# A fused vision-text kernel: the last stage's mixture of MLPs in a new order on every engine, and the recurrence's first groups prepared in other places

## The diff under test

In the last stage all four engines get new orders. TensorE's turn `i` now starts with the previous group's second layer 2 and ends with the first layers 0 and 1 of the next group; the two spreads of group `i - 1` stand further apart; the third layer is two functions, a shared part (with the biases) at the end of a turn and a weighed part early in a later one. ScalarE, VectorE and GpSimd follow: the second product with the weights, the scaling of the norm, `low`, and steps 0 and 1 of the gate lie in other turns. At the start of the recurrence the moments of groups 3, 4 and 5 and their roots come earlier, the columns of group 2 and its neighbours change places with keys and values of group 1, and `settled` goes from 4 to 6, so that groups 4 and 5 wait for their own sums alone. The matrix products, sums and copies are the same ones.

```diff
-        self.settled = 4 if phase == "t" else 3
+        self.settled = 6 if phase == "t" else 3
...
-        def steps(i, p, meanwhile=None):
+        def steps(i, p, meanwhile=None, late=None):
...
             accumulate(i, 2)
+            if late:
+                late()
             choose(i + 2, 0, 1, 2, 3, 4, 5)
             weigh(i, p, 3)
             accumulate(i, 3)
...
     def left_first_to_tensor(pe):
 
         pe.wait_ge(s_xt, NG)
-
-    def left_to_tensor(pe):
-
         pe.wait_ge(s_raw, NG)
         pe.wait_ge(s_v, NG)
+
+    def left_to_tensor(pe):
+
         pe.wait_ge(s_er, NG)
...
-        def third(g, p):
-            if not exists(g):
-                return
-            pe.wait_ge(s_z, 2 * g + 2)
+        def third_shared(g, p):
+            if not exists(g):
+                return
             pe.wait_ge(s_a2, 3 * g + 3)
+            pe.wait_ge(gate.s_wt, g + 1)
 
             wait(pe, s_yt, g)
             for s in range(2):
                 cols = slice(s * (N // 2), (s + 1) * (N // 2))
-                out = bank[YB][s * D:(s + 1) * D, 0:N // 2]
-                nc.tensor.matmul(out, w3[:, 0, :], h2[:, p, 0, cols], start=True, stop=False)
+                nc.tensor.matmul(bank[YB][s * D:(s + 1) * D, 0:N // 2], w3[:, 0, :], h2[:, p, 0, cols], start=True, stop=False)
             for s in range(2):
                 cols = slice(s * (N // 2), (s + 1) * (N // 2))
-                out = bank[YB][s * D:(s + 1) * D, 0:N // 2]
                 for m, w in enumerate((k.hi["fb3"], k.lo["fb3"])):
-                    nc.tensor.matmul(out, w[:, :], gate.wt[:, p, cols], start=False, stop=False)
+                    nc.tensor.matmul(bank[YB][s * D:(s + 1) * D, 0:N // 2], w[:, :], gate.wt[:, p, cols], start=False,
+                                     stop=False)
+
+        def third_weighed(g, p):
+            if not exists(g):
+                return
+            pe.wait_ge(s_z, 2 * g + 2)
...
         def steps(i, p):
             q = 1 - p
-            first(i, p, 0)
-            first(i, p, 1)
-            third(i - 2, p)
+            second(i - 1, q, 2)
             first(i, p, 2)
-            second(i, p, 0)
-            first(i, p, 3)
+            third_weighed(i - 2, p)
             if exists(i - 1):
 
                 wait(pe, n.added, i - 2)
                 gate.turn(pe, i - 1, bank[TB_])
+            first(i, p, 3)
             if exists(i + 1):
 
                 wait(pe, gate.s_dve, gate.OPS * i + 1)
                 n.turn_by_halves(pe, i + 1, q, bank[XB])
+            second(i, p, 0)
+            spread(i - 1, q, 0)
             first(i, p, 4)
-            spread(i - 1, q, 0)
+            turn_outputs(i - 2, p)
             second(i, p, 1)
-            spread(i - 1, q, 1)
-            turn_outputs(i - 2, p)
-            second(i, p, 2)
             if exists(i + 1):
                 pe.wait_ge(s_xt, i + 2)
                 gate.multiply(pe, i + 1, xt[:, q, :], bank[XB])
+            first(i + 1, q, 0)
+            spread(i - 1, q, 1)
+            first(i + 1, q, 1)
+            third_shared(i - 1, q)
...
         def steps(i, p):
             q = 1 - p
-            first(i, p, 0)
             if exists(i):
                 gate.exponentiate(act, i)
+            first(i, p, 2)
+            if exists(i - 1):
+
+                wait(act, s_y, i - 2)
+                gate.place(act, i - 1, q, k.columns(TB_))
             if exists(i - 2):
                 act.wait_ge(s_y, i - 1)
 
                 wait(act, s_ytr, i - 3)
                 nc.scalar.activation(yt[:, p, 0:N // 2], bank[YB][:, 0:N // 2], ACT.Identity, bias=k.c("sb3")).then_inc(s_yt, 1)
-            first(i, p, 2)
-            second(i, p, 0)
-            if exists(i - 1):
-
-                wait(act, s_y, i - 2)
-                gate.place(act, i - 1, q, k.columns(TB_))
             if exists(i + 1):
...
                 nc.scalar.activation(columns_of(xt[:, q, 0:N]), k.columns(XB), ACT.Copy).then_inc(s_xt, 1)
             first(i, p, 4)
+            second(i, p, 0)
             second(i, p, 1)
-            second(i, p, 2)
             if exists(i):
                 gate.tanh(act, i)
+            first(i + 1, q, 0)
             n.high_by_scalar(act, i + 2, p)
+            second(i, p, 2)
...
         def steps(i, p):
+            n.low(pool, i + 1, 1 - p)
             n.root(pool, i + 2, p)
             if exists(i):
                 gate.weigh(pool, i)
-            n.low(pool, i + 2, p)
...
         def steps(i, p):
             q = 1 - p
-            choose(i, 0)
+            weigh(i - 2, p, 1)
+            n.scale(dve, i + 1, q)
+            choose(i, 2)
             first(i, p, 1)
-            choose(i, 1)
-            n.stats(dve, i + 2, p, (0, 1))
-            choose(i, 2)
-            n.stats(dve, i + 2, p, (2,))
-            choose(i, 3)
-            n.stats(dve, i + 2, p, (3,))
-            choose(i, 4)
+            n.stats(dve, i + 2, p)
             n.aggregate(dve, i + 2, p, (0,))
-            choose(i, 5, 6)
+            choose(i, 3, 4)
             first(i, p, 3)
-            choose(i, 7, 8)
             n.aggregate(dve, i + 2, p, (1,))
-            choose(i, 9)
+            choose(i, 5)
+            n.aggregate(dve, i + 2, p, (2,))
+            choose(i, 6, 7, 8, 9)
             weigh(i - 1, q, 0)
-            choose(i, 10, 11)
-            n.aggregate(dve, i + 2, p, (2,))
-            n.centre(dve, i + 2, p)
-            choose(i, 12)
-            weigh(i - 1, q, 1)
-            choose(i, 13)
+            choose(i, 10, 11, 12)
             if exists(i - 2):
                 dve.wait_ge(s_ytr, i - 1)
                 out = bank[TB_][0:T, 0:GB * D].rearrange("p (b s e) -> p s b e", b=2, s=2)
                 h = k.H[:, group(i - 2), :].rearrange("p (s b) e -> p s b e", s=2)
                 nc.vector.tensor_tensor(h, h, out, ALU.add).then_inc(n.added, 1)
+            choose(i, 13)
+            n.centre(dve, i + 2, p)
             choose(i, 14)
-            n.scale(dve, i + 2, p)
-
-        return steps
+            choose(i + 1, 0, 1)
+
+        return steps, choose
...
             e(NG - 1, 1, meanwhile)
             mixing.left_to_tensor[1](pe)
             receptances(0, 0)
+            columns(2, 0)
+            e(NG, 0)
             keys_values(1, 1)
-            e(NG, 0)
             mixing.left_to_tensor[2](pe)
             sums(0, 0)
-            columns(2, 0)
             mixing.left_to_tensor[3](pe)
             pipeline(pe, t, 0, 2, NG - 6, NG - 3)
             pe.wait_ge(em.s_low, em.ALL_LOW)
...
             columns(1, 1)
+            normalise(2, 0)
             exp_keys(0, 0)
             copy_values(0, 0)
             exp_receptances(0, 0)
-            normalise(2, 0)
+            normalise(3, 1)
+            columns(2, 0)
             exp_keys(1, 1)
             copy_values(1, 1)
-            normalise(3, 1)
-            columns(2, 0)
             normalise(4, 0)
             copy_values(2, 0)
             e(NG, 0)
...
             root(2, 0)
             root(3, 1)
             low(2, 0)
+            root(4, 0)
             multiply(0, 0)
             low(3, 1)
-            root(4, 0)
             multiply(1, 1)
             e(NG, 0)
             pipeline(pool, t, 0, 2, NG - 6, NG - 3)
...
             moments(2, 0, range(3))
-            moments(3, 1, (0, 1))
-            e(NG - 1, 1)
+            moments(3, 1, range(3))
+            e(NG - 1, 1, late=lambda: moments(4, 0, range(3)))
             clip(0, 0)
-            moments(3, 1, (2,))
+            moments(5, 1, (0, 1))
             e(NG, 0)
-            moments(4, 0, range(3))
             clip(1, 1)
-            moments(5, 1, (0, 1))
             pipeline(dve, t, 0, 2, NG - 6, NG - 3, unroll=8)
             dve.wait_ge(em.s_mix, em.ALL_MIXED)
             t(NG - 2, 0)
-            m(-1, 1)
             t(NG - 1, 1)
+            m_choose(0, 0, 1)
             m(0, 0)
             t(NG, 0)
             pipeline(dve, m, 1, 4, NG - 4, NG + 1)
```

More of the change, by code:

```diff
@@ L1950, in spread @@
             last.then_inc(s_wb, 1)
-        def third(g, p):
+        def third_shared(g, p):
+            if not exists(g):
+                return
+            pe.wait_ge(s_a2, 3 * g + 3)
+            pe.wait_ge(gate.s_wt, g + 1)
+            wait(pe, s_yt, g)
+            for s in range(2):
+                cols = slice(s * (N // 2), (s + 1) * (N // 2))
+                nc.tensor.matmul(bank[YB][s * D:(s + 1) * D, 0:N // 2], w3[:, 0, :], h2[:, p, 0, cols], start=True, stop=False)
+            for s in range(2):
+                cols = slice(s * (N // 2), (s + 1) * (N // 2))
+                for m, w in enumerate((k.hi["fb3"], k.lo["fb3"])):
+                    nc.tensor.matmul(bank[YB][s * D:(s + 1) * D, 0:N // 2], w[:, :], gate.wt[:, p, cols], start=False,
+                                     stop=False)
+        def third_weighed(g, p):
             if not exists(g):
@@ L1955, in third @@
             pe.wait_ge(s_z, 2 * g + 2)
[L1956 to L1960, removed]
```

(9 more changed lines are left out.)

## The computation

```python
h = concat([patchify(x) @ W.T + b, txt], axis=1)              # (128, 93, 64)
h = h + window_attention(layernorm(h))
h = h + top2_of_8_experts_gelu(layernorm(h))
# third: a recurrence over the 93 tokens, per sequence
xk, xv, xr = token_shift_mix(layernorm(h))                     # three mixes of x[t] and x[t-1]
kk = exp(clip(xk @ Wk, -60, 30)); v = xv @ Wv; r = xr @ Wr
h = h + (sigmoid(r) * einsum('tu,buc->btc', W, kk * v) / cumsum(kk)) @ Wo
# fourth: x = layernorm(h)
shared = (relu(relu(x @ sW1 + sb1) @ sW2 + sb2)) @ sW3 + sb3   # 64 -> 64 -> 128 -> 64
expert = [(relu(relu(x @ eW1[e] + eb1[e]) @ eW2[e] + eb2[e])) @ eW3[e] + eb3[e] for e in range(4)]  # 64 -> 128 -> 64 -> 64
gates = softmax(x @ gW + gb); topv, topi = top_k(gates, 2); topw = softmax(topv)
h = h + shared + sum_over_top2(topw * expert[topi])
```

## Baseline

| what | value |
|---|---|
| measured time, median of 3 | 972.37 us (971.79 to 973.93) |
| the profiled execution's own time | 977.27 us |
| its span | 975.5 us |
| PE busy | 930.5 us (95%) |
| PE weight load busy | 727.9 us (75%) |
| DVE (VectorE) busy | 827.4 us (85%) |
| ACT (ScalarE) busy | 769.2 us (79%) |
| POOL (GpSimd) busy | 500.8 us (51%) |

### Its profile

One profiled execution on the slowest core, in us unless ns is written; L12 is line 12 of the kernel. 1 busy time (PEld: TensorE's weight loads), 2 busy tenths in 40 slices (PEclk: granted clock), 3 DMA queues, 4 the chain that ended last, 5 costly groups with the idle time before them and its releaser, 6 DMA issues.

```text
span 975.5 us, 39262 instructions
## 1 busy us (share of the span) xinstructions
PE 930.5 (95%) x12180; PEld 727.9 (75%) x12180; DVE 827.4 (85%) x3295; ACT 769.2 (79%) x1944; POOL 500.8 (51%) x1009
## 2 busy tenths in 40 slices
PE   5699999999989999999999999989999999999996
PEld 3367666666669999999999998878888566666664
DVE  2798999999968888888888878779999888888884
ACT  1688999999868788788887887869997777777773
POOL 2776778878732323323323333258886445444541
PEclk9699999999989999999999999979999999999997
DMA  6800000000012222222232222300000000000000
GB/s 218 282 7 10 3 2 1 0 0 0 2 33 66 66 77 81 63 63 64 69 84 69 63 63 66 83 16 1 0 0 2 7 18 16 14 13 16 16 15 18
DMA packets 18224, 41.21 MB, mean 42 GB/s; under 512 B 5217, under 2 KB 8961, under 8 KB 17614
## 3 DMA queue, kind: packets, MB, share of 16 engines
q1 hardware_dynamic: 18152, 40.31, 14.2%
HBM read 36.34 MB, written 3.43 MB: 41 GB/s over the span
## 4 chain that ended last, share of the span: by engine, by line
PE 59%; ACT 4%; DVE 4%; issue 4%; POOL 1%; DVEq 1%; ACTq 0%; POOLq 0%
PE bank L1424 16%; PE bank L1404 16%; PE bank L1938 5%; PE bank L1917 3%; PE bank L1692 3%; PE bank L1667 3%; PE bank L1948 2%; PE bank L1704 2%; PE bank L1983 2%; ACT m_wt L1337 2%; PE bank L1188 2%; PE bank L1439 1%; ACT m_h L2023 1%; ACT m_h L2032 1%; PE bank L1680 1%
## 5 line engine op out<-in xcount | busy, mean ns | idle before, releaser
L1487 ACT ACTIVATE e_hidden<-bank,consts 128x372 f32<-128x372 f32 x512 | 264.0, 567 | 70.3 <-PE bank L1404 68.4
L1424 PE MATMUL bank<-e_hidden,consts 128*64 128x186 f32 x2048 | 210.7, 321 | 0.1
L1404 PE MATMUL bank<-x_columns,w_hi 128*64 128x372 f16 x1024 | 170.7, 322 | 0.0
L1404 PE MATMUL bank<-x_columns,w_lo 128*64 128x372 f16 x1024 | 170.2, 321 | 0.0
L1424 PEld LDWEIGHTS bank<-e_hidden,consts 128*64 128x64 f32 x2048 | 156.5, 136 | 6.6 <-issue 0.7
L359 POOL TENSOR_TENSOR norm_parts<-normed,norm_parts 93x256 f16<-93x256 f32 x128 | 85.8, 671 | 138.2 <-DVE norm_parts L341 115.2
L271 POOL TENSOR_TENSOR var_eps<-variances,eps 93x4 f32<-93x4 f32 x96 | 37.5, 391 | 195.8 <-DVE variances L259 185.5
L1537 DVE SCALAR_TENSOR_TENSOR e_weighed<-bank,consts,e_weights 128x186 f32<-128x186 f32 x192 | 70.0, 406 | 40.1 <-PE bank L1424 36.2
L275 POOL TENSOR_TENSOR rstd<-var_eps,neghalf 93x4 f32<-93x4 f32 x96 | 99.4, 1035 | 7.5
L978 POOL TENSOR_TENSOR a_kmask<-a_k,consts 128x752 f32<-128x752 f32 x64 | 91.6, 1452 | 16.6 <-issue 6.6
L233 DVE BATCH_NORM_STATS2 stats<-residual 93x6 f32 (+1 forms) x512 | 83.9, 208 | 10.1 <-DMA residual<-tokens 9.7
(11 more groups left out here) (227 smaller groups left out, 2581.7 us busy)
## 6 DMA issues: line engine op xcount, KB each, us to landing
e_weights<-weights_by_expert SPq DMA_DIRECT2D x128, 186.0 KB, 3.6
pixels<-in_x SPq DMA_DIRECT2D x1, 3072.0 KB, 12.2
out<-residual SPq DMA_DIRECT2D x32, 93.0 KB
consts<-in_f SPq DMA_DIRECT2D x1, 2418.5 KB, 25.1
pixels<-in_x SPq DMA_DIRECT2D x2, 768.0 KB, 5.4
pixels<-in_x SPq DMA_DIRECT2D x1, 1536.0 KB, 9.7
residual<-in_txt SPq DMA_DIRECT2D x1, 1232.0 KB
residual<-in_txt SPq DMA_DIRECT2D x1, 1078.0 KB
```

The lines of the kernel that those rows point to most:

```text
L1404: last = nc.tensor.matmul(bank[HB[c % AHEAD]][s * D:(s + 1) * D, 0:N], w[:, c * 128 + s * D:c * 128 + (s + 1) * D], xt[:, p, 0:N], start=m ...
L1424: last = nc.tensor.matmul(of_pair(YB[j % 2])[s * D:(s + 1) * D, e, :], w2[:, c, :], hid[:, c % RING, s * HALF:(s + 1) * HALF], start=c % 2 ...
L1487: nc.scalar.activation(hid[:, c % RING, :], bank[HB[c % AHEAD]][:, 0:N], ACT.Gelu, bias=b1[:, c:c + 1], scale=1.0 / WS0).then_inc(s_g, 1)
```

## Measured

The kernel now needs 2.2% less time.

| what | before | after |
|---|---|---|
| measured time, median | 973.15 us | 952.25 us (951.37 to 952.75) |
| ratio, 95% interval | | 0.9776 (0.9762 to 0.9791) |
| the profiled execution's own time | 977.27 us | 952.41 us |
| its span | 975.5 us | 950.6 us |
| PE busy | 930.5 us (95%) | 910.6 us (96%) |

The kernel became 20.9 us faster. The 973.15 us are the median of four executions of before, one of which took 5082.98 us; the other three took 971.79 to 973.93 us.

What follows compares the result with a forecast made beforehand. TensorE was taken to set the last stage's turn, with VectorE allowing about 6.0 us. From 972.4 us, 10.5 for the turns and 3.5 for the recurrence's start left 958.4 us; predicted 959 us, range 952 to 968.

Steps and rivals of the forecast that it cites:

- The turn, forecast at 6.12 us: Last stage: spreads further apart hide TensorE's weight-load waits, a turn falls from 6.46 to 6.12 us, 10.5 us over 31 turns.
- the transition into the last stage: Entry from the recurrence into the last stage: claimed to give about nothing.
- The start of the recurrence, forecast at 3.5 us: Start of the recurrence: earlier moments and moved keys and values shorten the wait and keep the clock up, 3.5 us.
- 2.5 us for the wait: Start of the recurrence: earlier moments, and group 1's keys and values moved into TensorE's gap, take 2.5 us off.
- 1 us for the clock: After the start's wait: TensorE's clock stays up instead of half, up to 2 us more, of which half was counted.
- the shared half ahead of the weighed half: Last stage, third layer: its shared half placed before the weighed half helps both waits fall behind other matmuls; no separate size.
- The way to the other side: Last stage: VectorE becomes the limit and adds waits, turn 6.6 us, outweighing the start, 974.5 us; chance of slower 0.07.

## Afterwards

### Why the prediction had the direction right and was too small

The forecast was 959 us (952 to 968), a gain of 13.4 us on 972.4 us, from a sum of 14.0; measured were 952.25 us, a gain of 20.9 us on 973.15, and a ratio of 0.9776, which on 972.4 us is 950.6 us and under the range. The missing 7 us lie in three places: the turn of the last stage, mis-sized by 3.4 to 3.9 us; the last stage's end, 2.1 us that the sum did not have; and the start of the recurrence, short by 1 to 2 us.

**The main cause.** Two thirds of the gain are the turns of the last stage: 6.50 us each before, 6.04 us after, 13.9 to 14.4 us in 31 turns. In the old order TensorE came to the two spreads of the gate's weights before ScalarE had placed them and before VectorE had read the first spread out of its one bank; its weight loads waited 0.51 and 0.59 us there in a turn. In the new order other matmuls stand between, and the waits are 0.25 us and none. Two runs bear on it. With the new kernel's second spread alone moved ahead of a second layer, so that TensorE again met VectorE's unfinished product, its load waited 0.60 us a turn, the turn was 6.50 us again and the time 966.8 us, 14.5 us more. So the work between the two spreads, which covers VectorE's product, is needed for the whole of the turn's gain. It is not enough by itself: with the old kernel's two spreads alone moved later on TensorE, VectorE waited 0.83 us a turn for them, and the time was 990.3 us, 16.7 us more. Which of the moves on VectorE, ScalarE and GpSimd are needed beside it was not tried one by one.

**The turn, forecast at 6.12 us.** This step had the mechanism and missed the size. The old turn is 6.50 us on the mean of 31, where a single pair of rows gave 6.46 us, and the new one 6.04 us. The term, 10.5 us, was mis-sized by 3.4 to 3.9 us. The forecast counted half of the 1.10 us of waiting loads as lost, which off 6.46 is 5.91 us, and saw VectorE allow about 6.0 us, which would then be the bound; yet it took off only 0.34 us, for which it gives no reason. Measured were 0.45 to 0.46 us, 42% of the 1.10. Whether VectorE is what now holds the turn at 6.04 us is not shown: it is busy for 152.03 of 161.30 us, while TensorE's matmul records leave 0.33 us idle.

**The entry and the end of the last stage.** The forecast put the transition into the last stage at about nothing, and the end was not in its sum at all. For the entry that is about right. The gate's exponential runs once in each turn and marks it. From the experts' last fold (a VectorE sum just ahead of the recurrence) to the first gate exponential the full change takes 104.9 us against 105.9 us with the new start alone, but in the latter trace TensorE's granted clock fell to half there (0.79 on the mean of 8 us, against 1.00). With the old start and a full clock at the entry on both sides it is 109.1 us with the new last stage and 109.4 us with the old one (in the kernel whose two spreads, not yet reached there, stand later), 0.3 us. Why the clock falls there in some executions and not in others, with the same program up to that point, is open. For the end the step failed: from the last gate exponential to the end of the span it is 14.2 us against 16.3 us, both at full clock until the last matmul, 2.1 us. Of these, 1.5 lie between the last group's gate exponential and the start of the copy that places its gate weights (951.52 to 958.97 us with the start alone changed, 936.36 to 942.29 us after). The other 0.5 lie behind that copy: in the old order the shared part of the last third layer stands behind the wait for VectorE's last weighed product (it starts at 961.48 us, 0.20 us of it waiting), in the new one ahead of it. As the exponential itself may stand elsewhere in the new turn, entry and end are surest as a sum.

**The start of the recurrence, forecast at 3.5 us.** The cause that the forecast named held: GpSimd's root of group 3 waited for the variances of VectorE, and the product of keys and values stood behind it in GpSimd's order. With the start alone changed the kernel took 969.1 us, 4.5 us less; with the moments and one root put back in the new kernel, and TensorE's and ScalarE's new order kept, it took 957.9 us, 5.6 us more. So the term was short by 1 to 2 us. Its two parts, 2.5 us for the wait and 1 us for the clock, were mis-sized against each other. In the traces with the new last stage, with old and new start, the stretch from the fold to the first gate exponential falls by 4.2 us (109.1 to 104.9). The first sums start 1.9 us behind the fold in place of 3.7, which is 1.8 us of it; the other 2.4 us come later, where the clock stays up. The granted clock from 645 to 660 us is 1.00 of 2.4 GHz in all four kernels that have the new start whole. With the old start it is 0.66 in one trace and 0.77 in two others; there TensorE had stood idle for 2.7 us just before it fell to half. With only the moments and the root put back it is 0.89, behind 4.1 us of waiting. How much of the 2.4 us is the clock alone, and whether the early moments would do without the new order of columns and keys, no run separates.

**The split of the third layer.** The prediction named the shared half ahead of the weighed half among what hides the waits. Its place at the end of the turn before hides nothing: with both halves in one place, all else new, the kernel took 951.8 us, the same as with the split. That kernel still waits for the weighed products only behind the shared half, and what this is worth in a steady turn was not tried.

**The way to the other side.** VectorE as the limit, with a turn of 6.6 us, did not come about. (Its sum should read 972.4 + 4.3 - 2.5 = 974.2 us, not 974.5.) A turn of 6.50 us did come back when the second spread alone was moved ahead of a second layer, but with TensorE waiting for VectorE's product there.

On reading TensorE's busy time: the matmul records before showed 0.18 us idle in a turn (5.08 / 186.3 x 6.50), and the turn fell by 0.46 us. The Trainium skill says in "Perfetto Trace Analysis", section "Identifying the Most-Contended Engine", that matmul busy time is not a good measure of how close one is to the roofline, and that the matmul operations done as a share of the peak rate and the busy share of the weight loads are to be used instead. The traces agree on the matmul busy time, and the loads' share rises as the turn gets shorter: it goes from 62% (115.83 / 186.30) to 69% (111.10 / 161.30) of the last stage, while the matmuls' goes from 97% to 100%.

### What to carry to other kernels

When two engines pass one buffer back and forth within a turn, put other work of the first engine between the two uses that is at least as long as the other engine's step, and look at what the partner's order does with it; moving the calls of one engine alone cost as much here as the whole change of the last stage gains (16.7 us against 15.9). Price a reordering from the waits of the weight loads (1.10 us a turn, of which 0.46 came back) rather than from idle matmul time (0.18 us), take the turn as a mean over the stage, and price the fill and the drain by themselves. Where an engine in fixed order stands ahead of a product that the critical engine needs, look for what it waits for and make that earlier, on the engine that has time. Before you compare a stretch of two traces, compare the granted clock in it: two traces differed by 2.4 us in one such stretch in which their programs are the same.

### What was not expected

- The stage's end gained 2.1 us with no work removed, as much as four or five turns gain (0.46 us each).
- Moving the two spreads behind more matmuls in the old kernel, where TensorE had waited for them, made it 16.7 us slower: the late spreads came back to TensorE through the banks that VectorE and ScalarE emptied late.
- Putting back only the places of the moments on VectorE and of one root on GpSimd at the start of the recurrence cost 5.6 us of 952, with the new order of columns and keys on TensorE and ScalarE still there.
- The profiled execution of before was 4 us over its median, and these lie where its clock was half and another trace's full: 2.4 us ahead of the first gate exponential and 1.9 us behind the last one.
